# The reciprocal roots of six LayerNorms: from ScalarE's square root and VectorE's reciprocal to one GpSimd power

## The chip, the cores and the metric

The kernel runs on 8 cores of one Trainium2 chip. Every core runs the same program on its own 256 tokens (one of the eight sequences), and no core talks to another. The metric is the device time in microseconds (us) of the slowest core; the median over runs counts. The engines are named as in the profile: PE (TensorE matmuls) and PEld (its weight loads), DVE (VectorE), ACT (ScalarE), POOL (GpSimd) and SP (SyncE, which starts the transfers here).

## The reference

Six residual sub-layers run one after the other on `x` [8, 256, 128], each behind a LayerNorm over the 128 channels. The middle of the reference, with `_layernorm(x) = (x - mean) / sqrt(var + 1e-5)`:

```python
x = x + 0.5 * _L0_ffn_ref(_layernorm(x), ...)    # mixture of 8 experts and a shared one (top 2)
x = x + _L0_attn_ref(_layernorm(x), ...)         # state space layer, with a LayerNorm of its own inside
x = x + 0.5 * _L0_ffn_ref(_layernorm(x), ...)    # the mixture again, same weights
x = x + 0.5 * _L1_ffn_ref(_layernorm(x), ...)    # channel mixing
x = x + _L1_attn_ref(_layernorm(x), ...)         # splats (attention through 64 Gaussians)
x = x + 0.5 * _L1_ffn_ref(_layernorm(x), ...)    # channel mixing again, same weights
```

The state space layer begins with a second LayerNorm of the normed `x`. Its variance follows from that of the first one, so that the kernel needs one more reciprocal root there and no further statistics.

## The kernel before

A core holds its 256 tokens as two tiles of 128 tokens on the partitions (`TILES` = 2, index `t`), with the 128 channels along the free axis. All work is written out by hand in one order per engine, with semaphores between the engines. Each engine goes through the six stages in turn: `mixture(0)`, `state_space()`, `mixture(1)`, `channel_mixing(0)`, `splats()`, `channel_mixing(1)`. Their LayerNorms have the numbers `LN_MIX` = (0, 2), `LN_A` = 1, `LN_R` = (3, 5) and `LN_L` = 4.

A LayerNorm is a relay between DVE and ACT. On DVE, `centred(n)` takes the statistics of both tiles (`stat`, then `mv` with mean and variance) and subtracts the means (`xc`). As soon as both `mv` stand, ACT takes `sd = sqrt(var + eps)` of a [128, 2] tile in one ACTIVATE (`deviation`, L366). DVE's `one_over_deviation` makes `rstd` of it (L519), and `normed` multiplies (`xh`, L515). PE then transposes `xh` (`turn`, L823), and the stage's matmuls follow. For `LN_A` two roots are taken, `a_sd2` and `sd`, and so two reciprocals, `a_r2` (which feeds the layer) and `rstd` (which feeds `a_xh1`, added to the residual by POOL).

The square root sits in another ACT function table than the functions of the stages (Silu and Tanh, Exp and Tanh, Exp and Ln). So the program loads the table for Sqrt at the end of each stage and the stage's own table right after the root (`deviation_then_tables`, L370): 12 table loads in all.

Before each LayerNorm's transposes PE runs matmuls whose result nobody reads (`keep_clock`, L829, counts in `WARM`); they fill the time of the LayerNorm. PE works in order, so the transposes come behind the last of them.

POOL has little to do: small products of parameters (`setup`, `setup_mixing`), the sums over the experts (`add`, L308), and in `state_space` the residual addition and two products for `a_skip`. In `mixture(1)` it begins with `setup_mixing`, whose results the stages after the mixture use.

`mixture(0)` runs while the weights (`w_raw`, 4.5 MB) are still being loaded; `mixture(1)` finds them in place.

Of the kernel before, what the change touches and what calls it, by code (L numbers as in the profile page):

```python
# [83 lines left out]
def macaron_kernel(nc, x_in, w_in_all, early_in, side_in, out):  # L84
    with ExitStack() as ctx:
# [3 lines left out]
        def sem(name):  # L89
            return ctx.enter_context(nc.semaphore(name))  # L90
# [38 lines left out]

        x = sb("x_res", [P, TOK])  # L130
        stat, mv = sb("stat", [P, TILES, 6]), sb("mv", [P, TILES, 2])
        sd, rstd = sb("sd", [P, TILES]), sb("rstd", [P, TILES])
        eps_col, eps2_col = sb("eps_col", [P, 1]), sb("eps2_col", [P, 1])
        xc, xh = sb("xc", [P, TOK]), sb("xh", [P, TOK])


# [22 lines left out]

        prod = sb("prod", [P, 4, P])  # L160
        conv_in = sb("conv_in", [P, 3, P])
        a_sd2, a_r2 = sb("a_sd2", [P, TILES]), sb("a_r2", [P, TILES])
        a_xh1, xn_pad = sb("a_xh1", [P, TOK]), sb("xn_pad", [P, TOK + 2])
        a_xact, a_sz, a_l, a_relu, a_dl = (sb(n, [P, TOK]) for n in ("a_xact", "a_sz", "a_l", "a_relu", "a_dl"))
        a_dA, a_Bx, a_dB, a_cg, a_skip, a_h, a_hC = (
# [23 lines left out]
        def y_bank(q):  # L189
# [15 lines left out]
        ln_bn, ln_stats, ln_xc, ln_sd, ln_rstd, ln_xh, ln_T = (  # L205
            sem(n) for n in ("ln_bn", "ln_stats", "ln_xc", "ln_sd", "ln_rstd", "ln_xh", "ln_T"))
# [12 lines left out]
        a_sd2_made, a_rstd2, a_xh1_made, a_res, a_xn = (  # L219
            sem(n) for n in ("a_sd2_made", "a_rstd2", "a_xh1_made", "a_res", "a_xn"))  # L220
# [82 lines left out]
        @block.gpsimd  # L303
        def _(pool):
            def add(f, q):
                pool.wait_ge(y_read, f * LAST + q + 1)
                wait(pool, acc_added, f * POOL_ADDS + q - 1)
                pool.tensor_tensor(acc[:, :], acc[:, :], weighted[q - 1][:, :], ALU.add).then_inc(acc_added, 1)  # L308

            def setup():  # L310

                pool.wait_ge(side_loaded, 16)
                pool.tensor_tensor(p_sq[:, :], sp_("pT"), sp_("pT"), ALU.mult)
                pool.tensor_tensor(amp2[:, :], sp_("amp", S), sp_("amp", S), ALU.mult)
                for n, m in enumerate("kr"):
                    pool.tensor_scalar(one_minus[:, n:n + 1], sp_("mu_" + m), -1.0, 1.0, ALU.mult, ALU.add)
                for n in range(3):
                    last = pool.tensor_tensor(conv_in[:, n, :], sp_("w_in", hi=P),
                                              sp_("conv_w_rows", lo=n * P, hi=(n + 1) * P), ALU.mult)
                last.then_inc(pool_setup, 1)  # L320

            def setup_mixing():
                pool.wait_ge(pool_setup, 1)
                for n, m in enumerate("kr"):
                    w = sp_(f"w{m}T")
                    pool.tensor_scalar(mix[m, 0][:, :], w, sp_("mu_" + m), None, ALU.mult)
                    pool.tensor_scalar(mix[m, 1][:, :], w, one_minus[:, n:n + 1], None, ALU.mult)
                pool.wait_ge(inv_made, 1)
                pool.tensor_tensor(p_scaled[:, :], sp_("pT"), inv_rows[:, :], ALU.mult)
                pool.tensor_tensor(x2_scaled[:, :], nhalf[:, :], inv_rows[:, :], ALU.mult).then_inc(pool_setup, 1)  # L330
                pool.wait_ge(pool_setup, 2)
                pool.tensor_tensor(p2_scaled[:, :], p_sq[:, :], x2_scaled[:, :], ALU.mult).then_inc(pool_setup, 1)

            def mixture(f):
                if f == 0:
                    setup()
                else:
                    setup_mixing()
                for q in range(1, POOL_ADDS + 1):
                    add(f, q)  # L340

            def state_space():

                pool.wait_ge(a_xh1_made, TILES)
                pool.tensor_tensor(x[:, :], x[:, :], a_xh1[:, :], ALU.add).then_inc(a_res, 1)

                pool.wait_ge(a_act, TILES)
                pool.tensor_scalar(a_skip[:, :], a_xact[:, :], sp_("D"), None, ALU.mult).then_inc(a_Dx, 1)
                pool.wait_ge(a_Dx, 1)
                pool.wait_ge(a_gate, 1)  # L350
                pool.tensor_tensor(a_skip[:, :], a_skip[:, :], a_sz[:, :], ALU.mult).then_inc(a_skip_made, 1)

            pool.iota(expert_no_i[:, :], pattern=[[1, E]], base=0, channel_multiplier=0).then_inc(pool_consts, 1)
            pool.wait_ge(dve_consts, 1)
            mixture(0)
            state_space()
            mixture(1)

        @block.scalar
        def _(act):  # L360
            SQRT, SILU, EXP_TANH = "sqrt_and_others", "silu_and_others", "exp_and_others"

            def deviation(n):

                act.wait_ge(ln_stats, TILES * (n + 1))
                act.activation(sd[:, :], mv[:, :, 1], ACT.Sqrt, bias=eps_col[:, :]).then_inc(ln_sd, 1)  # L366

            def deviation_then_tables(n, tables):
                deviation(n)
                act.preload_act_table_set(tables)  # L370

            def silu(f, j):
                q, i = j // 2, 2 * (j % 2)
# [45 lines left out]
            def state_space():  # L419


                act.wait_ge(ln_stats, TILES * (LN_A + 1))
                act.activation(a_sd2[:, :], mv[:, :, 1], ACT.Sqrt, bias=eps2_col[:, :], scale=1.0 + EPS)\
                    .then_inc(a_sd2_made, 1)
                deviation(LN_A)
# [8 lines left out]
                act.preload_act_table_set(SILU)  # L434
                for t in range(TILES):
                    act.wait_ge(a_conv_mm, t + 1)
                    act.activation(tile(a_xact, t), a_conv[t][:, 0:P], ACT.Silu, bias=sp_("conv_b")).then_inc(a_act, 1)
# [34 lines left out]
                    act.activation(l_E[0:S, t * P:(t + 1) * P], l_ET[t][0:S, 0:P], ACT.Copy,  # L472
                                   scale=amp2[:, :]).then_inc(l_E_made, 1)

            act.preload_act_table_set(SQRT)
            act.wait_ge(dve_consts, 1)
            deviation_then_tables(LN_MIX[0], SILU)
            act.wait_ge(early_loaded, 16)
            mixture(0)
            act.preload_act_table_set(SQRT)  # L480
            state_space()
            act.preload_act_table_set(SQRT)
            deviation_then_tables(LN_MIX[1], SILU)
            mixture(1)
            act.preload_act_table_set(SQRT)
            deviation_then_tables(LN_R[0], EXP_TANH)
            channel_mixing(0)
            act.preload_act_table_set(SQRT)
            deviation_then_tables(LN_L, EXP_TANH)
            splats()  # L490
            act.preload_act_table_set(SQRT)
            deviation_then_tables(LN_R[1], EXP_TANH)
            channel_mixing(1)

        @block.vector
        def _(dve):
            def centred(n):
# [7 lines left out]
                for t in range(TILES):  # L505
                    dve.wait_ge(ln_bn, TILES * n + t + 1)
                    dve.bn_aggr(mv[:, t, :], stat[:, t, :]).then_inc(ln_stats, 1)  # L507
                for t in range(TILES):
                    dve.wait_ge(ln_stats, TILES * n + t + 1)
                    dve.tensor_scalar(tile(xc, t), tile(x, t), mv[:, t, 0:1], None, ALU.subtract).then_inc(ln_xc, 1)  # L510

            def normed(n, dst, r, done):
# [4 lines left out]
            def one_over_deviation(n):  # L517
                dve.wait_ge(ln_sd, n + 1)
                dve.reciprocal(rstd[:, :], sd[:, :]).then_inc(ln_rstd, 1)  # L519
                dve.wait_ge(ln_rstd, n + 1)  # L520
# [190 lines left out]

            def state_space():
                centred(LN_A)
                dve.wait_ge(a_sd2_made, 1)
                dve.reciprocal(a_r2[:, :], a_sd2[:, :]).then_inc(a_rstd2, 1)
                dve.wait_ge(a_rstd2, 1)
                normed(LN_A, xh, a_r2, ln_xh)
                one_over_deviation(LN_A)
                dve.wait_ge(ln_T, TILES * LN_A + 1)
                dve.tensor_scalar(xn_pad[:, 1:P + 1], xh_T[0][:, 0:P], sp_("gamma"), sp_("beta"), ALU.mult, ALU.add)\  # L720
                    .then_inc(a_xn, 1)
                normed(LN_A, a_xh1, rstd, a_xh1_made)

                for t in range(TILES):
# [389 lines left out]
```

## Time and profile before

| | |
|---|---|
| median of 3 runs | 107.54 us (107.31 to 107.58) |
| the profiled execution | 106.87 us |
| its span, first to last instruction of the slowest core | 104.7 us (the cores: 103.1 to 104.7) |
| PE busy | 95.4 us (91%) |
| DVE busy | 73.1 us (70%) |
| ACT busy | 69.3 us (66%) |
| POOL busy | 19.0 us (18%) |
| chain that ended last, by engine | PE 57%, DVE 16%, DMA 15%, ACT 6% |

Times in the rows are microseconds from the start of the span. A row of a timeline gives the start, the duration (of all of them where several are merged, as x2), the engine, the line, the operation, output and inputs; what stands in brackets is the idle time of that engine before it and what ended it. A "128x2" is partitions by elements on each. The 2.17 us between the span and the execution's own time lie around the program.

### The profile page before, as it was taken

To read this page: it belongs to the slowest core of one execution; us is meant where nothing else is said; L and a number is where in the kernel's file an instruction comes from. 1 tells how busy PE (TensorE), PEld (TensorE's weight loads), DVE (VectorE), ACT (ScalarE), POOL (GpSimd) and SP (SyncE) were. 2 spreads that over 40 slices of the span, in tenths; PEclk is the share of its full clock that TensorE was granted. 3 is DMA by queue.
4 is the path that set the end of the run, shared out by engine and by line. 5 is a ranking of instruction groups with operands and counts; after the bars stand their busy time and mean duration, and the time that the engine had idled before them with its cause. 6 is when DMAs were issued, how large, how long until landed. Compare 5 with 4: busy or idle time off the path is not lost.

```text
span 104.7 us, 2036 instructions; the slowest of 8 cores (103.1 to 104.7 us)
## 1 busy us (share of the span) xinstructions
PE 95.4 (91%) x689; PEld 88.2 (84%) x689; DVE 73.1 (70%) x253; ACT 69.3 (66%) x149; POOL 19.0 (18%) x34
## 2 busy tenths in 40 slices
PE   6897999999959879979998999999999999998890
PEld 6785999999949759968895999999999998986780
DVE  4636986688079977636884699798799394854942
ACT  4335899989882380389936776777777735868640
POOL 1000000045035350028910000000456300000000
PEclk9999999999999999999999999999999999999999
DMA  2899999972830000000000000027000000000001
GB/s 73 90 288 324 319 306 344 331 300 52 172 141 0 0 0 6 0 0 0 0 0 0 6 0 3 1 85 268 6 0 0 0 6 3 0 0 0 0 0 50
DMA packets 2633, 8.31 MB, mean 79 GB/s; under 512 B 304, under 2 KB 832, under 8 KB 2496
## 3 DMA queue, kind: packets, MB, share of 16 engines
q1 hardware_dynamic: 2624, 8.19, 26.3%
q8 instruction: 5, 0.08, 0.3%
q14 instruction: 4, 0.03, 0.1%
HBM read 8.04 MB, written 0.15 MB: 78 GB/s over the span
## 4 chain that ended last, share of the span: by engine, by line
PE 57%; DVE 16%; DMA 15%; ACT 6%; issue 3%; SPq 1%; DVEq 0%; ACTq 0%
PE z L837 7%; PE z L840 6%; PE z L843 6%; DMA w_raw<-w 5%; DMA w_bc<-w_rows 5%; PE y L906 5%; DMA w_rows<-wT 4%; PE z L829 4%; PE y L876 3%; PE y L837 3%; PE y L840 2%; PE y L843 2%; DVE h_lo L610 2%; DVE weighted L636 2%; DVE w_lo L622 2%
## 5 line engine op out<-in xcount | busy, mean ns | idle before, releaser
L384 ACT ACTIVATE h<-z,early_params 128x256 f32<-128x256 f32 x72 | 30.0, 474 | 10.1 <-PE z L843 9.8
L837 PE MATMUL z<-xT_hi,w_hi 128*128 128x256 f32 x72 | 23.3, 323 | 0.0
L840 PE MATMUL z<-xT_lo,w_hi 128*128 128x256 f32 x72 | 20.2, 281 | 0.0
L843 PE MATMUL z<-xT_hi,w_lo 128*128 128x256 f32 x72 | 20.2, 280 | 0.0
L308 POOL TENSOR_TENSOR acc<-acc,weighted 128x256 f32<-128x256 f32 x12 | 10.2, 848 | 33.6 <-DVE weighted L636 33.1
L610 DVE TENSOR_TENSOR h_lo<-h,h_hi 128x512 fp32r<-128x512 f32 x17 | 13.8, 812 | 1.4 <-ACT h_hi L393 1.0
L837 PEld LDWEIGHTS z<-xT_hi,w_hi 128*128 128x128 f32 x72 | 13.6, 189 | 1.2 <-issue 0.8
L840 PEld LDWEIGHTS z<-xT_lo,w_hi 128*128 128x128 f32 x72 | 13.6, 189 | 0.4
L843 PEld LDWEIGHTS z<-xT_hi,w_lo 128*128 128x128 f32 x72 | 13.5, 188 | 0.0
L622 DVE TENSOR_TENSOR w_lo<-w_raw,w_hi 128x512 fp32r<-128x512 f32 x16 | 11.4, 723 | 2.4 <-ACT w_hi L398 2.3
L906 PE MATMUL y<-h,w_raw 128*128 128x256 f32 x44 | 11.3, 379 | 0.0
L398 ACT ACTIVATE w_hi<-w_raw 128x512 fp32r<-128x512 f32 x15 | 9.6, 642 | 2.1 <-DMA w_raw<-w 2.1
L837 PE MATMUL y<-h_hi,w_hi 128*128 128x256 f32 x26 | 7.6, 293 | 2.3 <-DVE h_lo L610 2.3
L636 DVE SCALAR_TENSOR_TENSOR weighted<-y,early_params,w_bc 128x256 f32<-128x256 f32 x10 | 4.8, 477 | 5.2 <-DMA w_bc<-w_rows 3.2
L829 PE MATMUL y<-w_hi 128*128 128x256 f32 x59 | 8.0, 288 | 0.0
L906 PEld LDWEIGHTS y<-h,w_raw 128*128 128x128 f32 x44 | 7.5, 189 | 0.6
L829 PEld LDWEIGHTS y<-w_hi 128*128 128x128 f32 x59 | 7.3, 191 | 0.4 <-DVE a_l L730 0.4
L837 PEld LDWEIGHTS y<-h_hi,w_hi 128*128 128x128 f32 x26 | 4.9, 188 | 3.1 <-issue 3.1
L840 PE MATMUL y<-h_lo,w_hi 128*128 128x256 f32 x26 | 7.3, 281 | 0.0
L843 PE MATMUL y<-h_hi,w_lo 128*128 128x256 f32 x26 | 7.3, 281 | 0.0
L366 ACT ACTIVATE sd<-mv,eps_col 128x2 f32<-128x2 f32 x6 | 1.8, 293 | 7.5 <-DVE mv L507 7.5
L829 PE MATMUL z<-w_hi 128*128 128x256 f32 x50 | 6.7, 287 | 0.0
(232 smaller groups left out, 193.3 us busy)
## 6 DMA issues: line engine op xcount, KB each, us to landing
w_raw<-w SPq DMA_DIRECT2D x9, 512.0 KB, 10.6
side_params<-side SPq DMA_DIRECT2D x1, 1221.0 KB, 16.7
w_bc<-w_rows SPq DMA_DIRECT2D x2, 512.0 KB, 4.6
w_bc<-w_rows SPq DMA_DIRECT2D x2, 384.0 KB, 5.4
x_res<-x SPq DMA_DIRECT2D x1, 128.0 KB, 2.6
out<-x_res SPq DMA_DIRECT2D x2, 64.0 KB, 1.5
early_params<-early SPq DMA_DIRECT2D x1, 107.0 KB, 2.7
w_rows<-wT SPq DMA_DIRECT2D x2, 8.0 KB
```

The source lines that it names most:

```text
L308: pool.tensor_tensor(acc[:, :], acc[:, :], weighted[q - 1][:, :], ALU.add).then_inc(acc_added, 1)
L384: last = act.activation(h[n % H_BUFS][:, n2 * TOK:(n2 + 1) * TOK], z[n % Z_BANKS][:, n2 * TOK:(n2 + 1) * TOK], ACT.Silu, bias=bias1(q, i + ...
L398: act.activation(wt(w_hi, layer, q), wt(w_raw, layer, q), ACT.Copy).then_inc(hi_split, 1)
L610: dve.tensor_tensor(h_lo[buf][:, :], h[n % H_BUFS][:, :], h_hi[buf][:, :].bitcast(F32), ALU.subtract)\
L622: dve.tensor_tensor(wt(w_lo, layer, q), wt(w_raw, layer, q), wt(w_hi, layer, q).bitcast(F32), ALU.subtract).then_inc(lo_split, 1)
L636: dve.scalar_tensor_tensor(weighted[q - 1][:, :], y_bank(q)[:, 0:TOK], bias2(q), w_bc[:, q - 1, :], ALU.add, ALU.mult).then_inc(y_read, 1)
L829: pe.matmul(b[:, 0:TOK], wt(w_hi, 1, 0, 0), wt(w_hi, 1, 0)[:, 0:TOK], start=True, stop=True)
L837: pe.matmul(dst, hi, m_hi, start=start, stop=False)
L840: pe.matmul(dst, hi, m_lo, start=False, stop=False)
L843: return pe.matmul(dst, lo, m_hi, start=False, stop=stop)
L876: last = pe.matmul(y[b][:, 0:P], rows, wt(w_raw, 2, q, i), start=i == 0, stop=i == IT - 1)
L906: last = pe.matmul(dst, wt(w_raw, 2, q, i), h[n % H_BUFS][:, cols], start=i == 0, stop=i == IT - 1)
```

## The change

The Sqrt on ACT and the reciprocal on DVE go. DVE adds `eps` to the variances of both tiles (`var_eps`, [128, 2]) as soon as the statistics stand and ahead of the two subtractions; POOL raises that to the power -0.5 against a constant tile `minus_half`; DVE's multiplications wait for POOL. `LN_A` gets two additions on DVE and two powers on POOL, its second one waited for later than before, behind `xn_pad`. The Sqrt table is no longer loaded, nor the tables that were loaded behind it: 4 table loads are left.

```diff
@@ GpSimd
+            def one_over_deviation(n):
+                pool.wait_ge(ln_var, n + 1)
+                pool.tensor_tensor(rstd[:, :], var_eps[:, :], minus_half[:, :], ALU.pow).then_inc(ln_rstd, 1)
...
             def state_space():
+                pool.wait_ge(a_var2_made, 1)
+                pool.tensor_tensor(a_r2[:, :], a_var2[:, :], minus_half[:, :], ALU.pow).then_inc(a_rstd2, 1)
+                one_over_deviation(LN_A)
...
             pool.wait_ge(dve_consts, 1)
+            one_over_deviation(LN_MIX[0])
             mixture(0)
             state_space()
+            one_over_deviation(LN_MIX[1])
             mixture(1)
+            for n in (LN_R[0], LN_L, LN_R[1]):
+                one_over_deviation(n)
@@ ScalarE
-            def deviation(n):
-                act.wait_ge(ln_stats, TILES * (n + 1))
-                act.activation(sd[:, :], mv[:, :, 1], ACT.Sqrt, bias=eps_col[:, :]).then_inc(ln_sd, 1)
-            def deviation_then_tables(n, tables):
-                deviation(n)
-                act.preload_act_table_set(tables)
...
-            act.preload_act_table_set(SQRT)
+            act.preload_act_table_set(SILU)
             act.wait_ge(dve_consts, 1)
-            deviation_then_tables(LN_MIX[0], SILU)
             act.wait_ge(early_loaded, 16)
             mixture(0)
-            act.preload_act_table_set(SQRT)
             state_space()
-            act.preload_act_table_set(SQRT)
-            deviation_then_tables(LN_MIX[1], SILU)
+            act.preload_act_table_set(SILU)
             mixture(1)
-            act.preload_act_table_set(SQRT)
-            deviation_then_tables(LN_R[0], EXP_TANH)
+            act.preload_act_table_set(EXP_TANH)
             channel_mixing(0)
-            act.preload_act_table_set(SQRT)
-            deviation_then_tables(LN_L, EXP_TANH)
             splats()
-            act.preload_act_table_set(SQRT)
-            deviation_then_tables(LN_R[1], EXP_TANH)
             channel_mixing(1)
@@ VectorE, centred(n)
                     dve.bn_aggr(mv[:, t, :], stat[:, t, :]).then_inc(ln_stats, 1)
-                for t in range(TILES):
-                    dve.wait_ge(ln_stats, TILES * n + t + 1)
+                dve.wait_ge(ln_stats, TILES * (n + 1))
+                if n == LN_A:
+                    dve.tensor_scalar(a_var2[:, :], mv[:, :, 1], 1.0 + EPS, EPS * EPS, ALU.mult, ALU.add)\
+                        .then_inc(a_var2_made, 1)
+                dve.tensor_scalar(var_eps[:, :], mv[:, :, 1], EPS, None, ALU.add).then_inc(ln_var, 1)
+                for t in range(TILES):
                     dve.tensor_scalar(tile(xc, t), tile(x, t), mv[:, t, 0:1], None, ALU.subtract).then_inc(ln_xc, 1)
@@ VectorE, norm(n)
                 centred(n)
-                one_over_deviation(n)
+                dve.wait_ge(ln_rstd, n + 1)
                 normed(n, xh, rstd, ln_xh)
```

What this does to the order on the engines shows at three places.

ACT, at the end of `mixture(1)` and through `channel_mixing(0)` into `splats()`; first before:

```order
L485 ACT_TABLE_LOAD
L366 ACTIVATE sd<-mv,eps_col 128x2
L370 ACT_TABLE_LOAD
L458 ACTIVATE r_relu<-z 128x128
L458 ACTIVATE r_relu<-y 128x128
L461 ACTIVATE r_gate<-z 128x128
L461 ACTIVATE r_gate<-SA 128x128
L488 ACT_TABLE_LOAD
L366 ACTIVATE sd<-mv,eps_col 128x2
L370 ACT_TABLE_LOAD
L466 ACTIVATE l_sq<-SA 128x128
L466 ACTIVATE l_sq<-z 128x128
```

The same stretch of ACT now:

```order
L478 ACT_TABLE_LOAD
L454 ACTIVATE r_relu<-z 128x128
L454 ACTIVATE r_relu<-y 128x128
L457 ACTIVATE r_gate<-z 128x128
L457 ACTIVATE r_gate<-SA 128x128
L462 ACTIVATE l_sq<-SA 128x128
L462 ACTIVATE l_sq<-z 128x128
```

Two roots and three of four loads are gone; the one load left brings the table for Exp and Tanh.

DVE, from the end of the state space layer into `mixture(1)`; before:

```order
L759 TENSOR_TENSOR x_res<-SA,x_res 128x128
L504 BN_STATS stat<-x_res 128x6 x2
L507 BN_AGGR mv<-stat 128x2 x2
L510 TENSOR_SCALAR xc<-x_res,mv 128x128 x2
L519 RECIPROCAL rstd<-sd 128x2
L515 TENSOR_SCALAR xh<-xc,rstd 128x128 x2
L681 CAST xT_hi<-SF 128x128
```

And now:

```order
L744 TENSOR_TENSOR x_res<-SA,x_res 128x128
L492 BN_STATS stat<-x_res 128x6 x2
L495 BN_AGGR mv<-stat 128x2 x2
L500 TENSOR_SCALAR var_eps<-mv 128x2
L502 TENSOR_SCALAR xc<-x_res,mv 128x128 x2
L507 TENSOR_SCALAR xh<-xc,rstd 128x128 x2
L668 CAST xT_hi<-SF 128x128
```

One small instruction behind the subtractions became one ahead of them; all LayerNorms read so.

POOL, from the state space layer into `mixture(1)` (`a_skip` belongs to the former, `mix_k` to `p_scaled` are `setup_mixing`); before:

```order
L345 TENSOR_TENSOR x_res<-x_res,a_xh 128x256
L348 TENSOR_SCALAR a_skip<-a_xact,side_params 128x256
L351 TENSOR_TENSOR a_skip<-a_skip,a_sz 128x256
L326 TENSOR_SCALAR mix_k<-side_params 128x128
L327 TENSOR_SCALAR mix_k<-side_params,one_minus 128x128
```

And now (`a_r<-a_var` is the power for `a_r2`, the names being printed without their numbers):

```order
L349 TENSOR_TENSOR a_r<-a_var,minus_half 128x2
L312 TENSOR_TENSOR rstd<-var_eps,minus_half 128x2
L352 TENSOR_TENSOR x_res<-x_res,a_xh 128x256
L355 TENSOR_SCALAR a_skip<-a_xact,side_params 128x256
L358 TENSOR_TENSOR a_skip<-a_skip,a_sz 128x256
L312 TENSOR_TENSOR rstd<-var_eps,minus_half 128x2
L330 TENSOR_SCALAR mix_k<-side_params 128x128
L331 TENSOR_SCALAR mix_k<-side_params,one_minus 128x128
```

Two powers stand ahead of the residual addition, and the seven instructions of `setup_mixing` now stand behind the power of `mixture(1)`.

## Rows read from the trace of the kernel before

**Rows 1.** Chain that ended last: start, duration, engine, output and line.

```profile
54.42 1.28 ACT L370
55.72 0.45 ACT xT L405 x2
...
90.82 0.22 DVE mv L507 x2
...
91.42 0.17 DVE rstd L519
91.62 0.30 DVE xh L515
```

**Rows 2.** Timeline of the splats' LayerNorm and what follows.

```profile
91.09 0.29 ACT L366 ACTIVATE sd<-mv,eps_col 128x2 f32<-128x2 f32 x1
...
91.95 0.14 PEld L823 LDWEIGHTS SA<-early_params,xh 128*128 128x128 f32 x1 [0.32 <-DVE xh L515]
...
92.69 0.28 ACT L466 ACTIVATE l_sq<-SA 128x128 f32<-128x128 f32 x1
```

**Rows 3.** Timeline of the first channel mixing's LayerNorm.

```profile
86.07 0.48 DVE L515 TENSOR_SCALAR xh<-xc,rstd 128x128 f32<-128x128 f32 x2
86.41 0.14 PEld L823 LDWEIGHTS SF<-early_params,xh 128*128 128x128 f32 x1
```

**Rows 4.** Timeline of the second mixture's LayerNorm.

```profile
54.64 0.48 DVE L515 TENSOR_SCALAR xh<-xc,rstd 128x128 f32<-128x128 f32 x2
55.03 0.14 PEld L823 LDWEIGHTS SA<-early_params,xh 128*128 128x128 f32 x1
...
55.35 0.38 PE L823 MATMUL z<-early_params,xh 128*128 128x128 f32 x2
...
55.89 0.27 ACT L405 ACTIVATE xT<-z 128x128 f32<-128x128 f32 x1
```

**Rows 5.** Timeline of the first mixture's and the state space layer's LayerNorms.

```profile
8.03 0.69 DVE L622 TENSOR_TENSOR w_lo<-w_raw,w_hi 128x512 fp32r<-128x512 f32 x1 [1.07 <-ACT w_hi L398]
...
42.98 0.48 DVE L515 TENSOR_SCALAR xh<-xc,a_r 128x128 f32<-128x128 f32 x2
...
44.20 0.14 PEld L823 LDWEIGHTS SF<-early_params,xh 128*128 128x128 f32 x1
```

**Rows 6.** Groups by line and shape, VectorE: count, total us, mean ns, idle before.

```profile
L582 DVE TENSOR_SCALAR tw<-th_diff 128x2 f32<-128x2 f32 x4 | 0.5, 161 | 0.0
```

**Rows 7.** Timeline, VectorE and GpSimd in the state space layer: a hand-over to GpSimd.

```profile
45.01 0.47 DVE L515 TENSOR_SCALAR a_xh<-xc,rstd 128x128 f32<-128x128 f32 x2
...
45.56 0.73 POOL L345 TENSOR_TENSOR x_res<-x_res,a_xh 128x256 f32<-128x256 f32 x1 [6.11 <-DVE a_xh L515]
```

**Rows 8.** Groups by line and shape, GpSimd.

```profile
L308 POOL TENSOR_TENSOR acc<-acc,weighted 128x256 f32<-128x256 f32 x12 | 10.2, 848 | 33.6 <-DVE weighted L636 33.1
...
L316 POOL TENSOR_SCALAR one_minus<-side_params 128x1 f32<-128x1 f32 x2 | 0.9, 458 | 0.0
...
L314 POOL TENSOR_TENSOR amp<-side_params 64x1 f32<-64x1 f32 x1 | 0.2, 238 | 0.0
```

**Rows 9.** Timeline of GpSimd: the first and last instruction of setup_mixing's seven.

```profile
49.19 0.61 POOL L326 TENSOR_SCALAR mix_k<-side_params 128x128 f32<-128x128 f32 x1
...
52.53 0.32 POOL L332 TENSOR_TENSOR p_scaled<-p_sq,x_scaled 128x64 f32<-128x64 f32 x1
73.62 0.74 POOL L308 TENSOR_TENSOR acc<-acc,weighted 128x256 f32<-128x256 f32 x1 [20.77 <-DVE weighted L636]
```

**Rows 10.** Groups by line and shape, VectorE: a product alone, and one beside setup_mixing.

```profile
L768 DVE TENSOR_TENSOR r_sq<-r_relu 128x128 f32<-128x128 f32 x4 | 1.2, 292 | 2.1 <-ACT r_relu L458 2.1
...
L755 DVE TENSOR_TENSOR a_hC<-a_h,a_cg 128x128 f32<-128x128 f32 x2 | 0.7, 376 | 0.0
```

**Rows 11.** The page's clock row (tenths), and a PE wait in the state space layer.

```profile
PEclk9999999999999999999999999999999999999999
...
45.38 0.91 PE L956 MATMUL z<-xn_pad,conv_in 128*128 128x128 f32 x6 [0.70 <-ACT xn_pad L432]
```

More of the change, by code:

```diff
@@ L131, in macaron_kernel @@
         stat, mv = sb("stat", [P, TILES, 6]), sb("mv", [P, TILES, 2])
-        sd, rstd = sb("sd", [P, TILES]), sb("rstd", [P, TILES])
-        eps_col, eps2_col = sb("eps_col", [P, 1]), sb("eps2_col", [P, 1])
+        var_eps, rstd = sb("var_eps", [P, TILES]), sb("rstd", [P, TILES])
+        minus_half = sb("minus_half", [P, TILES])
         xc, xh = sb("xc", [P, TOK]), sb("xh", [P, TOK])
@@ L161, in macaron_kernel @@
         conv_in = sb("conv_in", [P, 3, P])
-        a_sd2, a_r2 = sb("a_sd2", [P, TILES]), sb("a_r2", [P, TILES])
+        a_var2, a_r2 = sb("a_var2", [P, TILES]), sb("a_r2", [P, TILES])
         a_xh1, xn_pad = sb("a_xh1", [P, TOK]), sb("xn_pad", [P, TOK + 2])
@@ L204, in macaron_kernel @@
         x_done = sem("x_done")
-        ln_bn, ln_stats, ln_xc, ln_sd, ln_rstd, ln_xh, ln_T = (
-            sem(n) for n in ("ln_bn", "ln_stats", "ln_xc", "ln_sd", "ln_rstd", "ln_xh", "ln_T"))
+        ln_bn, ln_stats, ln_xc, ln_var, ln_rstd, ln_xh, ln_T = (
+            sem(n) for n in ("ln_bn", "ln_stats", "ln_xc", "ln_var", "ln_rstd", "ln_xh", "ln_T"))
         xT_copied, xT_hi_made, xT_split = sem("xT_copied"), sem("xT_hi_made"), sem("xT_split")
@@ L217, in macaron_kernel @@
             sem(n) for n in ("acc_added", "acc_summed", "accT_ready", "w_last_made", "x_biased", "x_summed", "y_last_mm"))
-        a_sd2_made, a_rstd2, a_xh1_made, a_res, a_xn = (
-            sem(n) for n in ("a_sd2_made", "a_rstd2", "a_xh1_made", "a_res", "a_xn"))
+        a_var2_made, a_rstd2, a_xh1_made, a_res, a_xn = (
+            sem(n) for n in ("a_var2_made", "a_rstd2", "a_xh1_made", "a_res", "a_xn"))
         a_mm, a_dt_mm, a_conv_mm, a_z_mm, a_act, a_gate = (
@@ L354, in _ @@
             pool.wait_ge(dve_consts, 1)
+            one_over_deviation(LN_MIX[0])
             mixture(0)
             state_space()
+            one_over_deviation(LN_MIX[1])
             mixture(1)
+            for n in (LN_R[0], LN_L, LN_R[1]):
+                one_over_deviation(n)
         @block.scalar
         def _(act):
-            SQRT, SILU, EXP_TANH = "sqrt_and_others", "silu_and_others", "exp_and_others"
-            def deviation(n):
-                act.wait_ge(ln_stats, TILES * (n + 1))
-                act.activation(sd[:, :], mv[:, :, 1], ACT.Sqrt, bias=eps_col[:, :]).then_inc(ln_sd, 1)
-            def deviation_then_tables(n, tables):
-                deviation(n)
-                act.preload_act_table_set(tables)
+            SILU, EXP_TANH = "silu_and_others", "exp_and_others"
             def silu(f, j):
@@ L419, in state_space @@
             def state_space():
[L422 to L425, printed above, removed]
                 act.wait_ge(setup_mm, 1)
@@ L515, in normed @@
                     dve.tensor_scalar(tile(dst, t), tile(xc, t), r[:, t:t + 1], None, ALU.mult).then_inc(done, 1)
[L517 to L520, printed above, removed]
             def norm(n):
                 centred(n)
-                one_over_deviation(n)
+                dve.wait_ge(ln_rstd, n + 1)
                 normed(n, xh, rstd, ln_xh)
@@ L713, in state_space @@
                 centred(LN_A)
-                dve.wait_ge(a_sd2_made, 1)
-                dve.reciprocal(a_r2[:, :], a_sd2[:, :]).then_inc(a_rstd2, 1)
                 dve.wait_ge(a_rstd2, 1)
                 normed(LN_A, xh, a_r2, ln_xh)
-                one_over_deviation(LN_A)
                 dve.wait_ge(ln_T, TILES * LN_A + 1)
@@ L721, in state_space @@
                     .then_inc(a_xn, 1)
+                dve.wait_ge(ln_rstd, LN_A + 1)
                 normed(LN_A, a_xh1, rstd, a_xh1_made)
@@ L800, in _ @@
             dve.memset(ones[:, :], 1.0).then_inc(ones_made, 1)
-            for ap, value in ((eps_col[:, :], EPS), (eps2_col[:, :], EPS * EPS), (nhalf[:, :], -0.5),
+            for ap, value in ((minus_half[:, :], -0.5), (nhalf[:, :], -0.5),
                               (r1[RH:RH + 1, :], 1.0), (xn_pad[:, 0:1], 0.0), (xn_pad[:, TOK + 1:], 0.0), (xT_pad[:, 0:1], 0.0),
```

1 line of the change is left out of this document (removed).

## Prediction, before the result was known

> **What bounds the kernel now.** I read the chain that ended last first, since a change to a relay between engines is worth what the chain loses or gains there. The ACT square root, one table load and the DVE reciprocal lie on it: the load is followed at once by the copies of `xT` in the second mixture, and in the last 15 us the statistics, the reciprocal and the multiplication follow one another [rows 1]. PE is busy 91% of the span, but at a LayerNorm it stands behind `xh`; so I then read a timeline around each of the six, for what PE's first transpose waits for there. The durations of small instructions, and all of POOL's, come from the groups by line and shape.
>
> **The relay before.** In the splats' LayerNorm the last `mv` ends at 90.82 + 0.22 = 91.04. The root follows at 91.09 and ends at 91.38 [rows 2]; the reciprocal starts 0.04 us later at 91.42 and takes 0.17; the multiplication starts at 91.62 [rows 1]. From the statistics to `xh` that is 0.58 us.
>
> **The relay now.** The addition of `eps` is a small DVE instruction behind another: 0.03 us after the statistics (the gap from reciprocal to multiplication in [rows 1]), 0.16 us long (a 128x2 TENSOR_SCALAR takes 161 ns [rows 6]). The hand-over from DVE to POOL took 0.08 us (45.01 + 0.47 = 45.48 to 45.56 [rows 7]). Then the power, of unknown duration D. No row shows POOL handing to DVE; I take the 0.04 us of ACT's hand-over above. Sum: 0.03 + 0.16 + 0.08 + D + 0.04 = 0.31 + D. `xh` is therefore later by s = D - 0.27. It can't be earlier by more than some 0.05: the two subtractions, a pair of 0.47 us as in [rows 7], now begin behind the addition, and the multiplication stands behind them.
>
> **D** is not in the trace. The lower bound is the smallest POOL instruction that reads two tensors, 0.24 us for 64x1 [rows 8]: a power of two columns can't be dispatched more cheaply than a product of one. The upper bound is an estimate: the dearest small POOL row, 0.458 us on 128x1, plus the arithmetic of a whole mean 128x256 addition, 0.848 us [rows 8], so 1.31. Between them I take 0.73, the 128x256 addition that ran undisturbed [rows 7]. The choice is mine: a logarithm, a product and an exponential are far more arithmetic than one product, and [rows 7, 8] say that 0.73 - 0.24 = 0.49 us buys 255 more columns of additions, so over a hundred simple steps for each of two columns. With D = 0.73, s = 0.46.
>
> The GPSIMD Engine Reference of the Trainium skill, section Performance versus the Vector engine, counts some 2.6 cycles for each element of a two-input addition beside the price of dispatch. Taken for the power too, that leaves nothing beside dispatch, D at the lower bound of 0.24, and the sum would come out below the time before; the first rival below prices that. The trace agrees for additions; a power is in no row.
>
> **What s costs at each LayerNorm.**
> - First channel mixing: the first half of `xh` starts at 86.07, takes 0.30 as in [rows 1] and ends at 86.37; the first transpose's weights load at 86.41 [rows 3]. No slack: +0.46.
> - Splats: PE's loads idle 0.32 us and start behind `xh` [rows 2]. No slack: +0.46. The last channel mixing repeats the pattern: +0.46.
> - Second mixture: `xh` ends at 54.64 + 0.30 = 54.94 and the load comes at 55.03 [rows 4]; beyond a hand-over of 0.04 that is 0.05 of slack, so +0.41. Here the removed table load pays: the copies of `xT` began at 55.72, 0.02 after the load, and the second at 55.89. Without the load the second copy waits only for its transpose, which ends at 55.35 + 0.38 = 55.73 [rows 4], and starts at 55.77. Gain 0.12; net +0.29.
> - State space layer: `xh` ends at 42.98 + 0.30 = 43.28, yet the transposes' load comes at 44.20, behind PE's filler matmuls [rows 5]. Slack 44.20 - 0.04 - 43.28 = 0.88. Hidden up to s = 0.88, D = 1.15. The second power there is waited for only behind `xn_pad`, and its use, `a_xh1`, goes into a residual addition with no hurry.
> - First mixture: DVE idles 1.07 us before `w_lo` for weights that are still coming [rows 5]. Hidden up to s = 1.07.
>
> **The other table loads.** Eight of twelve go, 1.28 us each [rows 1], but the rest ran while ACT had nothing else to do. Only the splats' one ended where the next ACTIVATE began: root end 91.38, plus 1.28, is 92.67, and the square starts at 92.69 [rows 2]. PE had its own matmuls ahead of what needs that square, so I count 0 here, with 0.32 as the far bound (the transposes' load at 91.95 [rows 2], a pair of transposes of 0.38 as in [rows 4] and a hand-over of 0.04 give 92.37).
>
> **POOL's queue.** `setup_mixing` ran from 49.19 to 52.85 beside the state space layer's scan, seven instructions; now they stand behind the second mixture's power, at about 55. They must be done before the first expert addition at 73.62 [rows 9], 14 us of cover after the move. What they leave is relief: the products `a_hC` took 376 ns beside them, an undisturbed one of that size 292 [rows 10]. Two of those give 0.17 at most, nothing at least; I count -0.10.
>
> **Sum:** 3 x 0.46 + 0.29 - 0.10 = +1.57. The profiled execution took 106.87 us (span 104.7 plus 2.17 around it, which the change doesn't touch), so 108.44 there. That execution is 0.67 below the median of the runs, 107.54; on the median I predict 107.54 + 1.57 = 109.1. The change breaks even at s = 0.07, D = 0.34. About 0.3% (0.32 us) is what a measurement of this kernel can tell from no change.
>
> **The rivals.**
> - *Faster: a cheap power.* At D = 0.24 every relay is level or 0.03 shorter: -0.09 at the three late ones, -0.12 for the copies, -0.17 relief, so -0.38 and 107.2. If the splats' square was what PE waited for, another -0.32: 106.8. It decides at D of about 0.26. For it speaks that only two columns are computed; against it that the bound is the price of a mere product. Chance 0.06. The rule on elements quoted above would lead here.
> - *No measurable change:* D from 0.26 to 0.42, the losses and the gains cancel; 107.5. Chance 0.13.
> - *POOL and DVE in each other's way.* POOL's expert additions took 0.85 us on average beside a busy DVE; the residual addition of the same shape, alone, took 0.73 [rows 7, 8]. The power now starts while DVE does the subtractions. If it must wait for their end (0.03 + 0.1 + 0.47 = 0.60 after the statistics, not 0.27), or holds one back, 0.33 comes on top at four LayerNorms: +1.3, 110.4. Chance 0.17. SBUF — State Buffer in the Trainium skill, Who interferes with whom, states a lock of this kind: whichever of a GpSimd instruction and a VectorE one in a two-port mode starts first keeps the shared ports until it ends.
> - *A dear power,* over the bound, say D = 2.0: s = 1.73; three late ones 5.19, second mixture 1.56, and now the state space layer (0.85) and the first mixture (0.66) show, less 0.10: +8.2, 115.7. No row forbids it. PE's idle times would then exceed the 0.70 us that [rows 11] show under an undiminished clock (full 2.4 GHz in all slices), and the clock could join in. Chance 0.14.
>
> **How the numbers follow.** The forecast itself (D 0.42 to 1.31, nothing in the way) has 0.50. Faster 0.06, within 0.3% 0.13, slower 0.50 + 0.17 + 0.14 = 0.81. The range begins a little below level, 107.4, which leaves out the cheap power, and ends where the upper D leads: s = 1.04 gives 3 x 1.04 + (1.04 - 0.17) + 0.16 in the state space layer and no relief, +4.15, 111.7; the dear power stays outside.
>
> **What would show it.** The rows of `rstd` on POOL give D; the distance from `mv` to `xh` should read 0.31 + D in all six; PE's idle time before the transposes should grow by s in the two channel mixings and the splats, and not at all in the state space layer and the first mixture. In the second mixture ACT should copy right behind the transposes. `a_hC` should be near 292 ns. POOL's power starting over 0.1 us after `var_eps` ends would mean the interference. What would make it wrong: D below 0.35, or cover at the late LayerNorms that I missed.

## The result, and the profile after

The changed kernel takes 108.53 us (median of 13 runs, 108.16 to 109.05) beside 107.61 us of the kernel before (13 runs, 106.77 to 108.67): a ratio of 1.0102, 95% interval 1.0072 to 1.0132. It is slower by 1.0%: 0.92 us by the medians, 1.1 by the ratio, whose interval is 0.8 to 1.4 us. The forecast of +1.57 lies above that. The page of its profile, in the same form as the table of before:

```profile
span 106.3 us, 2025 instructions; the slowest of 8 cores (103.2 to 106.3 us)
PE 93.9 (88%) x689; PEld 86.5 (81%) x689; DVE 73.6 (69%) x252; ACT 55.8 (53%) x133; POOL 23.9 (22%) x41
PEclk9999999999999999999999999999999999999999
```

ACT lost 13.5 us of work, PE and DVE the same number of matmuls and about the same work, and the kernel got slower. The relay of the first channel mixing's LayerNorm, from its timeline (the rows that answer to [rows 3]):

```profile
85.53 0.30 DVE L495 BATCH_NORM_AGGREGATE mv<-stat 128x2 f32<-128x6 f32 x2
85.86 0.17 DVE L500 TENSOR_SCALAR var_eps<-mv 128x2 f32<-128x2 f32 x1
85.94 0.47 DVE L502 TENSOR_SCALAR xc<-x_res,mv 128x128 f32<-128x128 f32 x2
86.11 0.72 POOL L312 TENSOR_TENSOR rstd<-var_eps,minus_half 128x2 f32<-128x2 f32 x1 [3.00 <-DVE var_eps L500]
86.86 0.48 DVE L507 TENSOR_SCALAR xh<-xc,rstd 128x128 f32<-128x128 f32 x2 [0.45 <-POOL rstd L312]
87.20 0.14 PEld L808 LDWEIGHTS SF<-early_params,xh 128*128 128x128 f32 x1 [0.51 <-DVE xh L507]
```

From the end of `mv` at 85.83 the reader adds up 0.03, 0.17, 0.08 to POOL, the power's 0.72 and 0.03 back: 1.03 us to `xh`, and PE's loads idle 0.51 us behind it. The subtractions ran while the power did, were not slower than before (0.47 for the pair), and the power began 0.08 us after its input stood: neither held the other back. All six powers of that line in one group of the page:

```profile
L312 POOL TENSOR_TENSOR rstd<-var_eps,minus_half 128x2 f32<-128x2 f32 x6 | 4.3, 714 | 23.1 <-DVE var_eps L500 23.1
```

The mean is 714 ns. The splats' LayerNorm (to [rows 2]) and the second mixture's (to [rows 4]) in the timeline of after:

```profile
93.18 0.14 PEld L808 LDWEIGHTS SA<-early_params,xh 128*128 128x128 f32 x1 [0.76 <-DVE xh L507]
93.66 0.28 ACT L462 ACTIVATE l_sq<-SA 128x128 f32<-128x128 f32 x1 [3.08 <-PE SF L808]
```

```profile
55.79 0.61 POOL L330 TENSOR_SCALAR mix_k<-side_params 128x128 f32<-128x128 f32 x1
55.84 0.65 DVE L507 TENSOR_SCALAR xh<-xc,rstd 128x128 f32<-128x128 f32 x2 [0.45 <-POOL rstd L312]
56.29 0.14 PEld L808 LDWEIGHTS SA<-early_params,xh 128*128 128x128 f32 x1 [0.52 <-DVE xh L507]
...
56.77 0.28 ACT L407 ACTIVATE xT<-SA 128x128 f32<-128x128 f32 x1 [3.30 <-PE SF L808]
57.01 0.28 ACT L407 ACTIVATE xT<-z 128x128 f32<-128x128 f32 x1
```

ACT now idles before the square and before the copies: the loads that stood there are gone. In the second mixture the pair of `xh` takes 0.65 us instead of 0.48, beside the first of `setup_mixing`'s instructions. The first mixture's and the state space layer's rows (to [rows 5]), and the products `a_hC` (to [rows 10]):

```profile
8.36 0.69 DVE L609 TENSOR_TENSOR w_lo<-w_raw,w_hi 128x512 fp32r<-128x512 f32 x1 [1.33 <-ACT w_hi L400]
...
44.41 0.48 DVE L507 TENSOR_SCALAR xh<-xc,a_r 128x128 f32<-128x128 f32 x2 [0.40 <-POOL a_r L349]
45.14 0.14 PEld L808 LDWEIGHTS SF<-early_params,xh 128*128 128x128 f32 x1
52.79 0.47 DVE L740 TENSOR_TENSOR a_hC<-a_h,a_cg 128x128 f32<-128x128 f32 x2
```

DVE still idles 1.33 us before `w_lo`, and in the state space layer the transposes come 0.44 us after the first half of `xh` is done (44.41 + 0.29 = 44.70), behind the filler matmuls: both covers held. The two `a_hC` take 0.47 us instead of 0.68.

**Where the time went, stage by stage.** The first statistics of each LayerNorm are the marks between stages. On the eight cores of the execution before they agree to 0.03 us, except in the first mixture, which waits for transfers and varies by over a microsecond from core to core. Where the tensors lie lower, as in the changed kernel, the second mixture spreads too, by 0.1 to 0.45 us, for a reason that comes below. So a stage shows in one execution what a run's whole time hides. Before, slowest core:

```profile
41.72 0.47 DVE L504 BATCH_NORM_STATS2 stat<-x_res 128x6 f32<-128x128 f32 x2
53.38 0.47 DVE L504 BATCH_NORM_STATS2 stat<-x_res 128x6 f32<-128x128 f32 x2
84.81 0.48 DVE L504 BATCH_NORM_STATS2 stat<-x_res 128x6 f32<-128x128 f32 x2
```

After, slowest core:

```profile
42.66 0.48 DVE L492 BATCH_NORM_STATS2 stat<-x_res 128x6 f32<-128x128 f32 x2
54.11 0.47 DVE L492 BATCH_NORM_STATS2 stat<-x_res 128x6 f32<-128x128 f32 x2
85.14 0.47 DVE L492 BATCH_NORM_STATS2 stat<-x_res 128x6 f32<-128x128 f32 x2
```

The state space layer went from 11.66 to 11.45, and the second mixture from 31.43 to 31.03. All stages, as the mean over the cores of the profiled executions, from a stage's first statistics to the next stage's (the last to the end of DVE's work), with differences taken before rounding:

| us | before | after | difference | forecast |
|---|---|---|---|---|
| first mixture (least to greatest of the cores) | 37.83 (37.23 to 38.63) | 37.82 (36.41 to 39.34) | 0.0 | 0 |
| state space layer | 11.66 | 11.45 | -0.21 | -0.10 |
| second mixture | 31.43 | 31.04 | -0.39 | +0.29 |
| first channel mixing | 5.53 | 6.00 | +0.47 | +0.46 |
| splats | 6.78 | 7.20 | +0.42 | +0.46 |
| second channel mixing | 5.61 | 6.06 | +0.44 | +0.46 |
| sum | | | +0.73 | +1.57 |

The three late stages pay as forecast. The second mixture, which was to pay too, got shorter. Its PE shows how. The mixture's inputs `xT` and `h` are each split into a high and a low part (`_hi`, `_lo`, here called halves), which PE multiplies separately. These are weight loads 12 matmuls apart, six of them on `h`'s halves and six on `xT`'s; before:

```profile
76.46 0.19 PEld L837 LDWEIGHTS y<-h_hi,w_hi 128*128 128x128 f32 x1
...
77.88 0.19 PEld L837 LDWEIGHTS y<-h_hi,w_hi 128*128 128x128 f32 x1
```

And after:

```profile
75.97 0.19 PEld L822 LDWEIGHTS y<-h_hi,w_hi 128*128 128x128 f32 x1
...
77.33 0.19 PEld L822 LDWEIGHTS y<-h_hi,w_hi 128*128 128x128 f32 x1
```

1.42 us before, 1.36 after, in a stretch where PE has no gap: each matmul is some 5 ns faster, at the same granted clock of 1.00 (the full 2.4 GHz). The stage has 192 of them; at 4 to 5 ns each that is 0.8 to 0.9 us. Nothing in the change touches these matmuls, but it has one small tensor fewer ahead of `xc`, and in the compiled programs `xc` and all that lies behind it in SBUF (`xT`, `h`, their halves) moved down by 32 bytes.

### The profile page after: what moved, and what is told of

Same layout as the page of the kernel before. It is cut to its first block, busy times and chain, and to the rows that moved or that the text cites. A ratio compares the mean times of both kernels' runs of the same rounds, so it can differ in the third digit from the quotient of the medians.

```text
span 106.3 us, 2025 instructions; the slowest of 8 cores (103.2 to 106.3 us)
## 1 busy us (share of the span) xinstructions
PE 93.9 (88%) x689; PEld 86.5 (81%) x689; DVE 73.6 (69%) x252; ACT 55.8 (53%) x133; POOL 23.9 (22%) x41
## 4 chain that ended last, share of the span: by engine, by line
PE 54%; DMA 15%; DVE 14%; issue 9%; ACT 2%; POOL 2%; SPq 1%; POOLq 1%; DVEq 0%; ACTq 0%
PE z L822 6%; DMA w_raw<-w 6%; PE z L825 6%; PE z L828 6%; DMA w_bc<-w_rows 6%; PE y L891 5%; DMA w_rows<-wT 4%; PE y L861 3%; PE y L814 3%; PE y L822 3%; PE y L828 2%; PE y L825 2%; DVE h_lo L597 2%; POOL rstd L312 2%; DVE weighted L623 2%
## 5 line engine op out<-in xcount | busy, mean ns | idle before, releaser
L609 DVE TENSOR_TENSOR w_lo<-w_raw,w_hi 128x512 fp32r<-128x512 f32 x16 | 12.1, 762 | 2.3 <-ACT w_hi L400 2.2
L828 PEld LDWEIGHTS z<-xT_hi,w_lo 128*128 128x128 f32 x72 | 13.5, 188 | 0.0
L312 POOL TENSOR_TENSOR rstd<-var_eps,minus_half 128x2 f32<-128x2 f32 x6 | 4.3, 714 | 23.1 <-DVE var_eps L500 23.1
```

The lines of the kernel that those rows point to most:

```text
L312: pool.tensor_tensor(rstd[:, :], var_eps[:, :], minus_half[:, :], ALU.pow).then_inc(ln_rstd, 1)
L609: dve.tensor_tensor(wt(w_lo, layer, q), wt(w_raw, layer, q), wt(w_hi, layer, q).bitcast(F32), ALU.subtract).then_inc(lo_split, 1)
L828: return pe.matmul(dst, lo, m_hi, start=False, stop=stop)
```

## The experiments

Whole runs of these kernels differ by a microsecond and more for the first mixture's sake, so verdicts come from the stages; the ratio is given where several runs were made. In the table, means over the cores, stages with no entry as in the kernel that was edited:

| us | state space | second mixture | channel mixing 1 | splats | channel mixing 2 |
|---|---|---|---|---|---|
| before | 11.66 | 31.43 | 5.53 | 6.78 | 5.61 |
| before, all 32 bytes higher | 11.66 | 31.72 | | | |
| before, all 32 bytes lower | 11.66 | 30.66 | | | |
| before, only `xc` to `h_lo` lower | 11.66 | 30.67 | | | |
| before, only `xc` to `h` lower | 11.66 | 31.35 | | | |
| before, only `xc` to `xT_lo` lower | 11.66 | 31.37 | | | |
| before, all lower, `setup_mixing` later | 11.45 | 30.61 | | | |
| after | 11.45 | 31.04 | 6.00 | 7.20 | 6.06 |
| after, all at the old addresses | 11.45 | 31.84 | 6.00 | 7.20 | 6.05 |
| after, `setup_mixing` at its old place | 11.67 | 30.91 | 5.98 | 7.20 | 6.06 |
| after, late powers twice | 11.45 | 31.74 | 6.66 | 7.85 | 6.71 |
| after, early powers twice | 11.76 | 31.04 | 6.01 | 7.20 | 6.06 |
| after, no addition of `eps` | 11.46 | 30.94 | 5.80 | 6.99 | 5.85 |

**The addresses, undone.** Theory A said that the second mixture gained by the 32 bytes; the rival, by ACT's missing loads or POOL's order.

```diff
         minus_half = sb("minus_half", [P, TILES])
+        sb("pad", [P, 8])
         xc, xh = sb("xc", [P, TOK]), sb("xh", [P, TOK])
```

> The changed kernel with one unused 32-byte tensor behind the small ones, so that every tensor from xc on lies where it lay before the change (32 bytes higher than in the changed kernel). Theory A (the second mixture got shorter because its operands moved by 32 bytes, after one small tensor fewer): the pitch of PE's split matmuls goes from 113 back to 118 ns, the second mixture (first statistics to next statistics) from 31.0 to about 31.8 us, and the run from 108.5 to about 109.3, 1.018 of the kernel before. Rival (the second mixture gained from ACT's missing loads or POOL's new order): pitch 113 ns, 31.0 us, 1.010 as the changed kernel. The state space layer's 11.45 us: 11.45 if it gained from POOL's queue, 11.66 if from the addresses.

```profile
54.27 0.47 DVE L493 BATCH_NORM_STATS2 stat<-x_res 128x6 f32<-128x128 f32 x2
86.11 0.47 DVE L493 BATCH_NORM_STATS2 stat<-x_res 128x6 f32<-128x128 f32 x2
```

31.84 us, 0.80 more, on every core (31.83 to 31.85): theory A holds and the rival falls. The state space layer stayed at 11.45, so its gain has another cause. At equal addresses the change costs -0.21 + 0.41 + 0.47 + 0.42 + 0.44 = +1.53 us in these stages, or 1.014 of the kernel before. The run itself came to 1.0106 (1.0051 to 1.0160): the 1.018 expected lies outside that interval, the 1.014 of the stages inside, and six runs do not resolve the 0.80 us by themselves.

**The addresses, the other way.** The same pad in the kernel before, 32 bytes higher.

> The kernel before with one unused 32-byte tensor ahead of xc, so that xc and all behind it lie 32 bytes higher; nothing else. Theory A: the second mixture's matmul pitch falls from 118 to 113 ns and the stage from 31.4 to about 30.6 us if what counts is the place within 64 bytes; the run is 0.8 us faster, 0.9925 of the kernel before. Rival: no difference, 1.000.

```profile
54.29 0.47 DVE L505 BATCH_NORM_STATS2 stat<-x_res 128x6 f32<-128x128 f32 x2
86.01 0.48 DVE L505 BATCH_NORM_STATS2 stat<-x_res 128x6 f32<-128x128 f32 x2
```

31.72: slower by 0.29, not faster; the run 1.0064 (1.0026 to 1.0101). 32 bytes up and 32 bytes down are the same place within 64 bytes, so that this place does not explain it. Next, exactly the changed kernel's addresses in the kernel before:

```diff
-        eps_col, eps2_col = sb("eps_col", [P, 1]), sb("eps2_col", [P, 1])
+        eps_cols = sb("eps_cols", [P, 2])
+        eps_col, eps2_col = eps_cols[:, 0:1], eps_cols[:, 1:2]
...
```

> The kernel before with its two constant columns eps_col and eps2_col kept in one tensor of two columns, so that xc and all behind it lie 32 bytes lower, exactly where the changed kernel has them. Theory A' (what counts is the exact place of the operands, since 32 bytes higher made the stage 0.3 us longer and not shorter): the second mixture takes 31.43 - 0.80 = 30.63 us, the other stages as before (11.66, 5.53, 6.78, 5.61). Rival (the place only matters together with the changed kernel's order on POOL and ACT): 31.4.

```profile
55.03 0.48 DVE L505 BATCH_NORM_STATS2 stat<-x_res 128x6 f32<-128x128 f32 x2
85.94 0.48 DVE L505 BATCH_NORM_STATS2 stat<-x_res 128x6 f32<-128x128 f32 x2
```

This core took 30.91, the slowest of the eight by 0.2; their mean is 30.66, where 30.63 was expected. The gain belongs to the addresses alone, without power or missing loads. What this core lost shows near the stage's end: two loads on `h_hi` that otherwise follow in 0.11 us are 0.40 apart (82.17 and 82.57), and DVE had finished the last `h_lo` only at 82.46. With a faster PE, DVE's split becomes the limit on some cores; that is the spread named above.

**Which tensors.** The same edit with a pad further down, so that only a part lies lower: the pad ahead of `acc`, ahead of `h`, and ahead of `h_hi`.

```diff
+        sb("pad", [P, 8])
         acc = sb("acc", [P, TOK])
```

> As the kernel before with the joined columns, but 32 bytes of padding ahead of acc: only xc, xh, xT, its split halves, h and its split halves lie 32 bytes lower, all from acc on as before. If PE's operands are what counts: second mixture 30.63 us as with all of them moved. If weighted, w_bc or the gate's small tensors: 31.43.

> As the kernel before with the joined columns, but the padding ahead of h: only xc, xh, xT and its split halves lie 32 bytes lower. If the first layer's moving operand makes the whole gain: 30.63 us in the second mixture; if h and its halves: 31.43; if each contributes by its share of the matmuls, about 31.0.

> As the kernel before with the joined columns and 32 bytes of padding ahead of the split halves of h: xc to h lie 32 bytes lower, the halves of h and all behind them as before. If the place of h itself (written by ScalarE, read by VectorE) makes the gain: second mixture 30.66; if that of its halves, which PE reads: 31.37.

The marks around the second mixture of the first and the last of these, one kernel to a fence:

```profile
54.55 0.48 DVE L506 BATCH_NORM_STATS2 stat<-x_res 128x6 f32<-128x128 f32 x2
85.22 0.48 DVE L506 BATCH_NORM_STATS2 stat<-x_res 128x6 f32<-128x128 f32 x2
```

```profile
55.27 0.48 DVE L506 BATCH_NORM_STATS2 stat<-x_res 128x6 f32<-128x128 f32 x2
86.61 0.48 DVE L506 BATCH_NORM_STATS2 stat<-x_res 128x6 f32<-128x128 f32 x2
```

With `h_hi` and `h_lo` among those moved, the gain is whole (30.67); without them it is 0.06 to 0.08 (31.37, 31.35). So the halves of `h`, which PE reads as its moving operand and DVE and ACT write, must lie lower. Whether they suffice alone wasn't tried.

The traces say more of who is concerned. PE's loads in the last kernel, where `xT` lies lower and the halves of `h` do not, again 12 matmuls apart:

```profile
60.66 0.19 PEld L845 LDWEIGHTS z<-xT_hi,w_lo 128*128 128x128 f32 x1
...
62.02 0.19 PEld L845 LDWEIGHTS z<-xT_hi,w_lo 128*128 128x128 f32 x1
...
65.25 0.19 PEld L839 LDWEIGHTS y<-h_hi,w_hi 128*128 128x128 f32 x1
...
66.66 0.19 PEld L839 LDWEIGHTS y<-h_hi,w_hi 128*128 128x128 f32 x1
```

The twelve at the opening, all on `xT`, take 1.36 us; the twelve from the first one on `h_hi`, six of them on `xT`, take 1.41. In the first kernel, which has the halves lower as well, it is the other way on the core shown: 1.42 at the opening (59.96 to 61.38) and 1.36 from the first `h_hi` on (64.63 to 65.99). On all eight cores of either kernel the matmuls on `xT` follow the place of `h`'s halves from there on: 118 ns in the last kernel, 113 in the first. And the kernel before takes 118 at the opening, while nobody writes a half of `h`. So the pace goes with what PE reads, over all the matmuls that follow one another, and needs no writer at work. The opening itself takes 113 on some cores and 118 on others with `xT` lower, so that its place alone does not decide either; why is open.

**POOL's queue, undone.** `setup_mixing` back ahead of the second mixture's power.

```diff
...
             state_space()
+            setup_mixing()
             one_over_deviation(LN_MIX[1])
```

> The changed kernel with setup_mixing's seven POOL instructions back in their old place, ahead of the second mixture's power. If POOL's queue made the state space layer shorter: that layer goes from 11.45 back to 11.66 us (a_hC from 0.47 to about 0.68 for the pair), the run 0.2 us slower than the changed kernel, 1.012. Rival (the layer gained from addresses): 11.45, 1.010.

```profile
42.81 0.47 DVE L491 BATCH_NORM_STATS2 stat<-x_res 128x6 f32<-128x128 f32 x2
53.00 0.68 DVE L739 TENSOR_TENSOR a_hC<-a_h,a_cg 128x128 f32<-128x128 f32 x2
54.47 0.48 DVE L491 BATCH_NORM_STATS2 stat<-x_res 128x6 f32<-128x128 f32 x2
56.20 0.48 DVE L506 TENSOR_SCALAR xh<-xc,rstd 128x128 f32<-128x128 f32 x2 [0.45 <-POOL rstd L312]
```

The layer is back at 11.67 and `a_hC` at 0.68: the relief is POOL's. The expected loss in the whole run, 1.012, left something out: in its new place `setup_mixing` runs beside the second mixture's `xh` (0.65 a pair, here 0.48 again), and taking it away from there gains 0.13. That leaves some 0.06 us of loss by the stages. The run came to 1.0069 (1.0027 to 1.0111), which does not resolve it.

**The power's length.** Twice at the four late LayerNorms, and, in another kernel, twice at the first mixture and for the state space layer's first root.

```diff
...
                 pool.wait_ge(ln_var, n + 1)
+                if n in (LN_MIX[1], LN_R[0], LN_L, LN_R[1]):
+                    pool.tensor_tensor(spare[:, :], var_eps[:, :], minus_half[:, :], ALU.pow)
                 pool.tensor_tensor(rstd[:, :], var_eps[:, :], minus_half[:, :], ALU.pow).then_inc(ln_rstd, 1)
```

> The changed kernel with each power of the second mixture, both channel mixings and the splats done twice on POOL (the first result is thrown away; its tensor lies behind all others). Theory of the prediction (no slack at these four, the power's whole length on the path): 4 x 0.72 = 2.9 us more than the changed kernel, 111.4, 1.037. Rival (part of it hidden behind DVE or PE): under 2 us more. If PE's clock answers to the longer waits, over 3 us and a granted clock below 1.00 in those stretches.

```profile
93.78 0.69 POOL L314 TENSOR_TENSOR spare<-var_eps,minus_half 128x2 f32<-128x2 f32 x1 [5.29 <-DVE var_eps L503]
...
94.43 0.69 POOL L315 TENSOR_TENSOR rstd<-var_eps,minus_half 128x2 f32<-128x2 f32 x1
95.49 0.14 PEld L811 LDWEIGHTS SA<-early_params,xh 128*128 128x128 f32 x1 [1.40 <-DVE xh L510]
```

A second power behind a first starts 0.65 us later, and the stages grow by 0.70, 0.66, 0.65 and 0.65: 2.66 us, the whole of it (2.9 was expected, with 0.72 for each). Nothing at these four is hidden. The run came to 1.0324 (1.0254 to 1.0394). PE's loads idle up to 1.40 us here and the granted clock from the second mixture on stays at 1.00 on all cores, so the clock has no part in it.

> The changed kernel with the powers of the first mixture and the state space layer's first one done twice on POOL (first result thrown away). By the prediction's slack: the state space layer had 0.88 us, of which the changed kernel uses 0.50, so of 0.66 more about 0.28 show and the stage goes from 11.45 to 11.73; the first mixture (1.07 us of slack, 0.54 used) shows 0.1 at most, which its own spread of over 1 us between cores covers. Rival (more cover there): 11.45. Rival (no cover, as in the late ones): 12.1.

```profile
42.48 0.48 DVE L496 BATCH_NORM_STATS2 stat<-x_res 128x6 f32<-128x128 f32 x2
54.24 0.48 DVE L496 BATCH_NORM_STATS2 stat<-x_res 128x6 f32<-128x128 f32 x2
```

11.76 where 11.73 was expected: the cover behind the filler matmuls is as long as the prediction read it.

**The addition.** Left out, the power taken of `mv`'s variances directly (for both roots of the state space layer too, so `eps` is missing from the result).

```diff
-                pool.wait_ge(ln_var, n + 1)
-                pool.tensor_tensor(rstd[:, :], var_eps[:, :], minus_half[:, :], ALU.pow).then_inc(ln_rstd, 1)
+                pool.wait_ge(ln_stats, TILES * (n + 1))
+                pool.tensor_tensor(rstd[:, :], mv[:, :, 1], minus_half[:, :], ALU.pow).then_inc(ln_rstd, 1)
...
-                dve.tensor_scalar(var_eps[:, :], mv[:, :, 1], EPS, None, ALU.add).then_inc(ln_var, 1)
```

> The changed kernel with the addition of eps left out (the power is taken of the plain variance, for both roots; eps is missing from the result). If the addition and its hand-over stand on the path as the prediction has it (0.03 + 0.16 us): the distance from the first statistics to xh falls from 1.73 to about 1.53 us at each of the four late LayerNorms, channel mixings 5.81 and 5.86, splats 7.01, second mixture 30.85; 0.8 us in all. Rival (the subtractions then end last): less than 0.1 us at each.

```profile
85.31 0.47 DVE L492 BATCH_NORM_STATS2 stat<-x_res 128x6 f32<-128x128 f32 x2
86.83 0.48 DVE L506 TENSOR_SCALAR xh<-xc,rstd 128x128 f32<-128x128 f32 x2 [0.28 <-POOL rstd L312]
```

1.52 us from statistics to `xh` instead of 1.72, and 0.20 less in each of the last three stages, as expected. In the second mixture the first load on `xT` comes 0.20 earlier too (3.58 us after the first statistics on average, 3.79 in the changed kernel), but the stage gained only 0.10: on five of the eight cores PE then waits near the end for the last `h_lo`, up to 0.24 us. Even without the addition, POOL's relay is 0.22 to 0.27 us longer than ACT's and DVE's.

**The side effects without the change.** The kernel before with both things that gained: the lower addresses and a later `setup_mixing`.

```diff
...
                 else:
+                    pool.wait_ge(xT_split, TILES * 2)
                     setup_mixing()
...
```

> The kernel before, with Sqrt and all table loads as they were, plus the two side effects of the change alone: all tensors from xc on 32 bytes lower (the two constant columns joined), and setup_mixing begun only when the second mixture's transposed input is split. If these two are what the change gained: state space layer 11.45, second mixture 30.66 plus 0.1 for POOL beside it, the rest as before; 0.9 us faster than the kernel before, 0.992. Rival (they pay only beside the powers): 11.66 and 31.43, 1.000.

```profile
43.36 0.48 DVE L506 BATCH_NORM_STATS2 stat<-x_res 128x6 f32<-128x128 f32 x2
54.82 0.48 DVE L506 BATCH_NORM_STATS2 stat<-x_res 128x6 f32<-128x128 f32 x2
85.41 0.47 DVE L506 BATCH_NORM_STATS2 stat<-x_res 128x6 f32<-128x128 f32 x2
```

11.45 and 30.61 (mean; this core 30.59), nothing else changed: 1.03 us less in the stages, and 0.9893 of the kernel before in the runs (0.9834 to 0.9953; 107.34 us beside 108.03). By its ratio it beats both kernels, with Sqrt and all twelve table loads in place.

## Why the prediction was right, and where it was not

- **The relay and D: right.** 0.31 + D was the sum, and 1.03 with a D of 0.72 is what the rows add up to. D came out between 0.68 and 0.78 over all cores, at the 0.73 taken. That it came so close is luck: 0.73 was a choice between 0.24 and 1.31, taken from an addition of 256 columns, and no row had shown a power. The distance from statistics to `xh` grew by 0.47, 0.47, 0.43 and 0.44 us at the four late LayerNorms (s = 0.46).
- **The late stages: right.** +0.47, +0.42 and +0.44 for 0.46 each, and doubling the power showed that its whole length is on the path there. The load that had stood ahead of the splats' square gave nothing back, as counted: the distance to `xh` grew by 0.43 there, the stage by 0.42.
- **The hidden ones: right as far as it shows.** The first mixture shows nothing above its own spread, which could by itself hide half a microsecond; that DVE still waits 1.33 us ahead of `w_lo` speaks for the cover. The state space layer's cover of 0.88 us held to 0.03 when the power was doubled.
- **Second mixture: wrong as the prediction put it, "net +0.29".** It measured -0.39. Two things are in that. The relay's own part is +0.41 (at equal addresses): the copies did move up behind the transposes, but the prediction looked at `setup_mixing`'s move only for who waits for it and not for what it runs beside, `xh` itself, which costs 0.13; without that it is 0.28, close to the 0.29. And the place of the tensors in SBUF, which the prediction didn't consider at all, took 0.80 away. This is the term that the sum lacked. An edit to the list of small tensors was part of the change, though no line of its order on the engines shows it.
- **The relief: right in kind, too small.** 0.10 was counted and 0.17 the upper bound; it was 0.21. The bound took 292 ns for an undisturbed product of this size; the pair of `a_hC` went from 0.68 to 0.47 us from first start to end. The move costs 0.13 on the other side, so that 0.08 is left.
- **Rivals.** The cheap power, no measurable change and the dear power all fell to D. POOL and DVE were not in each other's way at the power, but were twice elsewhere: `setup_mixing` beside `a_hC`, and beside `xh`. The Trainium skill, SBUF — State Buffer, Who interferes with whom, names two cases: VectorE instructions with two SBUF inputs contend with GpSimd ones that read SBUF, and those in a two-port mode contend with GpSimd ones, the later of which waits for the whole of the earlier. The pair of `a_hC`, which has two inputs, agrees with the first at 0.68 us for 0.47. For `xh`, at 0.65 for 0.48, no run shows the mode, and the full wait does not show: its first half began at 55.84, behind `mix_k` at 55.79, and PE loaded it at 56.29, before `mix_k` ended at 56.40. Nor did the power and the subtractions beside it wait for each other.

The forecast of +1.57 stands beside +0.73 from the stages and 0.9 to 1.1 from the runs. The 0.2 to 0.4 us between the latter two lie within what the first mixture varies by from core to core and run to run, and stay unassigned. At equal addresses the stages give +1.53. That this is so near the forecast is partly luck: 0.12 more than counted in the second mixture and 0.11 more relief in the state space layer cancel.

## What to carry to other kernels

A shorter list on a busy engine is no gain when the path goes through a relay: 13.5 us of ScalarE work and eight table loads bought less than 0.2 us at any stage (the second mixture's relay cost 0.28 without `setup_mixing` beside `xh`, where 0.46 is the price of a LayerNorm), and one power on GpSimd of 0.7 us cost 0.41 to 0.47 at each LayerNorm whose cover was used up. Before an edit to small tensors is judged, compare where the large ones lie before and after, or hold them in place with a pad; and read effects of half a microsecond from stage marks, not from whole runs whose first stage varies by more.

## What the runs showed that was not expected

The place in SBUF of what PE reads changes the pace of its back-to-back matmuls: 31.72, 31.43 and 30.66 us for the same mixture with all tensors from `xc` on 32 bytes higher, as they were, and 32 bytes lower, 12 matmuls in 1.44, 1.42 and 1.36 us at a granted clock of 1.00. The halves of `h` decide it for the matmuls on `xT` between them too. The mechanism is open. A power of [128, 2] on GpSimd took 0.68 to 0.78 us, three times the smallest two-input product of [rows 8], and a second one right behind it 0.65 more.
